# Batch 0's q, k, v one tile deeper, with the experts' second weights turned inside it

**Trace summary.** The page is one execution under the profiler, slowest core; times in us unless marked ns, Lnnn a source line. Parts: engine busy times, 40 slices in busy tenths (PEclk is TensorE's granted clock), DMA queues, the critical chain, the costliest instruction groups (busy, mean ns, idle before and its releaser), DMA issues.

```text
span 1317.2 us, 38118 instructions
## 1 busy us (share of the span) xinstructions
PE 1268.1 (96%) x13420; PEld 978.2 (74%) x13420; DVE 1150.7 (87%) x2656; ACT 917.8 (70%) x1572; POOL 767.2 (58%) x663
## 2 busy tenths in 40 slices
PE   5699999999999999999999999999999999899997
PEld 2377777777777777777777777777777777788996
DVE  6799999999999999999999999999999888665443
ACT  4577777777777777777777777777777666556664
POOL 4555565757565665656665747574657453555444
PEclk8599999999999999999999999999999999999999
DMA  2422211212121122212111212121212011145542
GB/s 67 93 67 58 65 50 43 56 30 50 38 53 42 46 52 50 46 45 50 44 45 32 52 44 58 34 58 39 58 32 54 16 34 46 40 129 153 166 127 64
DMA packets 137754, 76.55 MB, mean 58 GB/s; under 512 B 93625, under 2 KB 131150, under 8 KB 137568
## 3 DMA queue, kind: packets, MB, share of 16 engines
q1 hardware_dynamic: 130944, 56.99, 19.1%
q0 software_dynamic: 6624, 17.12, 3.8%
HBM read 34.37 MB, written 19.18 MB: 41 GB/s over the span
## 4 chain that ended last, share of the span: by engine, by line
PE 79%; DVE 11%; issue 6%; POOL 1%; ACT 1%; DMA 0%; DVEq 0%; POOLq 0%; SPq 0%; ACTq 0%
PE ps_s L1202 27%; PE ps_o L1391 15%; PE ps_o L1394 14%; PE ps_s L1286 5%; DVE rest L1065 4%; PE ps_m L1318 4%; PE ps_m L1212 3%; PE ps_s L1274 3%; PE ps_s L1276 2%; PE ps_m L1362 2%; DVE qn L813 1%; PE ps_m L1214 1%; DVE ss L804 1%; DVE st L766 1%; DVE qs L831 1%
## 5 line engine op out<-in xcount | busy, mean ns | idle before, releaser
L665 ACT ACTIVATE probs<-ps_s 128x1024 f32<-128x1024 f32 x512 | 524.0, 1024 | 189.8 <-PE ps_s L1202 189.5
L1065 DVE TENSOR_TENSOR rest<-probs 128x1024 bf16<-128x1024 f32 x512 | 634.4, 1242 | 5.4 <-ACT probs L665 4.3
L1202 PE MATMUL ps_s<-q_T,k_T 128*128 128x512 f16 x2048 | 528.2, 381 | 5.7 <-issue 5.7
L1391 PE MATMUL ps_o<-v_hl,probs 128*128 128x129 bf16 x4096 | 520.6, 220 | 1.7 <-DVE rest L1065 0.7
L1394 PE MATMUL ps_o<-v_hl,rest 128*128 128x129 bf16 x4096 | 520.3, 220 | 0.0
L1391 PEld LDWEIGHTS ps_o<-v_hl,probs 128*128 128x128 bf16 x4096 | 401.4, 99 | 47.5 <-ACT o_raw L718 23.9
L1394 PEld LDWEIGHTS ps_o<-v_hl,rest 128*128 128x128 bf16 x4096 | 400.9, 98 | 13.8 <-issue 0.3
L507 POOL TENSOR_TENSOR o_sum<-o_raw 128x256 f32<-128x256 f32 x128 | 152.6, 1192 | 285.6 <-ACT o_raw L718 285.0
L1202 PEld LDWEIGHTS ps_s<-q_T,k_T 128*128 128x128 f16 x2048 | 180.0, 98 | 128.8 <-issue 8.8
L502 POOL TENSOR_TENSOR rq<-zz,power 128x10 f32<-128x10 f32 x64 | 163.1, 2549 | 33.7 <-DVE zz L806 33.3
L513 POOL TENSOR_TENSOR o_all<-o_sum,o_rin 128x256 f32<-128x256 f32 x128 | 101.8, 795 | 68.2 <-DVE o_rin L1073 36.5
(11 more groups left out here) (180 smaller groups left out, 1556.7 us busy)
## 6 DMA issues: line engine op xcount, KB each, us to landing
q_T<-routed_rows SPq DMA_DIRECT2D x71, 194.0 KB, 2.5
x_in<-in_L_attn_x_dram SPq DMA_DIRECT2D x64, 64.0 KB, 2.3
x_res<-in_L_attn_x_dram SPq DMA_DIRECT2D x64, 64.0 KB
pay<-mod_rows SPq DMA_DIRECT2D x64, 64.0 KB, 3.2
pj_in<-n_L_ffn_expert_proj_dram SPq DMA_DIRECT2D x8, 256.0 KB, 3.9
fc_sb<-in_L_ffn_expert_fc_dram SPq DMA_DIRECT2D x8, 256.0 KB, 4.0
routed_rows<-filler SPq DMA_DIRECT2D x8, 194.0 KB, 3.4
rows_f<-mod_rows SPq DMA_DIRECT2D x8, 192.0 KB, 3.5
```

What stands on the lines that cost most here:

```text
L665: a.activation(probs[:, k % RING, :], ps_s[:, k % 2, :, :].rearrange("p k n -> p (k n)"), ACT.Exp).then_inc(s_exp, 1)
L1065: v.tensor_tensor(rest[:, s % RING, :], pr, top(pr), ALU.subtract).then_inc(s_rest, 1)
L1202: last = te.matmul(ps_s[:, s2 % 2, jc, :], k_T[:, kp, part, ch * P:(ch + 1) * P], q_T[:, kp, half, h, :], start=(part == 0), stop=(part == 1))
L1391: te.matmul(o, top(probs[:, s1 % RING, :])[:, cols_], vv, start=(jj == 0 and jc == 0 and it % 2 == 0), stop=False, skip_group_check=True)
```

**Old kernel.**

| | before |
|---|---|
| median of 3 runs | 1320.17 us |
| profiled execution, its own time | 1318.95 us |
| its span in the trace | 1317.2 us |
| busy: TensorE, VectorE, ScalarE, GpSimd | 96%, 87%, 70%, 58% |
| chain that ended last, share by engine | PE 79%, DVE 11%, issue 6%, POOL 1%, ACT 1% |
| granted TensorE clock, mean | 0.983 |

**Reference program.**

```python
mod = (silu(c) @ wmod).reshape(8, 6, 1, -1)
sa, ca, ga, sb, cb, gb = mod[:, 0], ..., mod[:, 5]     # ga, gb: magnitude at least 0.25
h = layernorm(x) * (1 + ca) + sa
xn = layer_norm(h, norm_g)
q, (k, v) = xn @ Wq, split(xn @ Wkv)
q, k = l2norm(q * 16) * 4, l2norm(k) * 4
attn = softmax(einsum('bhid,bjd->bhij', q, k))
x = x + ga * layer_norm(einsum('bhij,bjd->bhid', attn, v) @ Wout, out_norm_g)
h = layernorm(x) * (1 + cb) + sb
e = argmax(softmax(h @ router_w.T))
x = x + gb * (square(relu(h @ expert_fc[e])) @ expert_proj[e].T)
```

**Patch.** In the first stage h, its transposed copy, q/k/v and the squares get two or four buffers (in memory that later stages use), the reciprocal root and what follows it run one tile later, and the first two transpositions stand ahead of the first product. The eight experts' second weights are loaded, transposed (now into `ps_o`) and copied in this stage, and in turns 0 to 7 no more. The products for the modulation move from tile 1 to tile 3, three small VectorE operations into turn 2, and the first two exponentials stand between the last tiles' parts.

```diff
+        h_fore = [h_a[:], o_sum[:].rearrange("p t d -> p (t d)")[:, 0:P]]
+        hT_fore = [hT_a[:], free[:, 0:P]]
+        qkv_fore = [qkv[:, 0, :], qkv[:, 1, :], free[:, P:P + WQ], free[:, P + WQ:P + 2 * WQ]]
+        sq_fore = [sq[:], free[:, P + 2 * WQ:P + 2 * WQ + NQK * DH]]
...
 # SyncE
+            def load_proj(e):
+                wait(sp, s_pj, e - 1)
+                sp.dma_start(pj_in[:, e % 2, :], proj[e]).then_inc(s_pw[e % 2], 16)
...
-                if t >= 2:
-                    turn_qk(t - 2, 0, t - 2, 0)
-            turn_qk(TB - 1, 0, TB - 1, 0)
+                if t >= 1:
+                    load_proj(t - 1)
+                if t >= 3:
+                    turn_qk(t - 3, 0, t - 3, 0)
+            for t in range(TB - 2, TB):
+                turn_qk(t, 0, t, 0)
...
                 if isinstance(b, int) and b == 0:
-                    wait(sp, s_pj, m - 1)
-                    sp.dma_start(pj_in[:, m % 2, :], proj[m]).then_inc(s_pw[m % 2], 16)
 # GpSimd
-                if t >= 1:
-                    rsqrt_qk(t - 1)
+                if t >= 2:
+                    rsqrt_qk(t - 2)
 # ScalarE
-            for t in range(TB + 1):
-                copy_hTa(t)
-                if t == TB:
-                    for k in range(LOOK):
-                        exp_scores(k - LOOK, k)
                 if t >= 2:
-                    high_v(t - 2, t % 2, 0, t - 2, 0)
-                    high_parts(t - 2, t - 2)
-                if t < TB:
-                    copy_qkv(t, t % 2)
-                    square_qk(t, t % 2)
...
+            copy_hT_fore(0)
+            copy_hT_fore(1)
+            for t in range(TB):
+                if t >= 2:
+                    copy_hT_fore(t)
+                if t >= 3:
+                    high_fore(t - 3)
+                copy_qkv(t, qkv_fore[t % 4], t - 3)
+                square_qk(t, sq_fore[t % 2], qkv_fore[t % 4], t - 1)
...
+                if t >= 2:
+                    copy_proj(t - 2)
+            copy_hT_fore(TB)
+            high_fore(TB - 3)
+            exp_scores(-2, 0)
+            high_fore(TB - 2)
+            exp_scores(-1, 1)
+            copy_proj(E - 2)
+            high_fore(TB - 1)
+            copy_proj(E - 1)
...
-                    if s == 4 and isinstance(b, int) and b == 0:
-                        wait(act, s_pj, m + 1)
-                        a.copy(pj_T[:, m, :, :], ps_m0[:].rearrange("p (j d) -> p j d", j=HC)).then_inc(s_pjc, 1)
 # VectorE
             for t in range(TB + 1):
-                make_h(t, t, t // TB)
+                make_h(t, t, t // TB, h_fore[t % 2], t - 1)
                 stats_h(t)
+                if t >= 3:
+                    normed_fore(t - 3)
...
-                if t >= 2:
-                    normed_qk(t - 2, t % 2)
-                    low_v(t - 2, t % 2, 0, t - 2)
-                if t >= 1:
-                    variance_h(t - 1)
-                    squared_norms(t - 1)
-                if t >= 2:
-                    low_parts(t - 2, t - 2)
+                if t >= 2:
+                    norms_fore(t - 2)
+                if t >= 3:
+                    low_parts(t - 3, t - 3)
...
+            normed_fore(TB - 2)
+            norms_fore(TB - 1)
+            low_parts(TB - 2, TB - 2)
+            normed_fore(TB - 1)
 # TensorE
+            turn_h_fore(0)
+            turn_h_fore(1)
+            pe.wait_ge(s_wf, 1)
+            for t in range(TB):
+                if t >= 2:
+                    turn_h_fore(t)
                 wait(pe, s_qcp, t)
-                turn_h(t)
...
+                project(t, hT_fore[t % 2])
+                if t == 3:
...
+                if t >= 2:
+                    turn_proj(t - 2)
+            pe.wait_ge(s_modcp, 1)
+            pe.wait_ge(s_rcp, 1)
+            scores(-1, 1, TB - 1, NS - 2)
+            turn_h_fore(TB)
+            scores(-1, 1, TB - 1, NS - 1)
+            turn_proj(E - 2)
+            turn_proj(E - 1)
...
-                    if s == 3 and isinstance(b, int) and b == 0:
-                        wait(pe, s_pw[m % 2], 16 * (m // 2 + 1))
-                        wait(pe, s_qcp, t + 1)
-                        wait(pe, s_y, r1 + 1)
-                        for j in range(HC):
-                            last = te.transpose(ps_m0[:, j * P:(j + 1) * P], pj_in[:, m % 2, j * P:(j + 1) * P], ident[:])
-                        last.then_inc(s_pj, 1)
```

More of the change, by code:

```diff
@@ L176, in build @@
         tok_i = sb("tok_i", [P, 4, 1], U32)
+        free = o_all[:].rearrange("p a t n -> p (a t n)")
+        WQ = INNER + 2 * DH
+        h_fore = [h_a[:], o_sum[:].rearrange("p t d -> p (t d)")[:, 0:P]]
+        hT_fore = [hT_a[:], free[:, 0:P]]
+        qkv_fore = [qkv[:, 0, :], qkv[:, 1, :], free[:, P:P + WQ], free[:, P + WQ:P + 2 * WQ]]
+        sq_fore = [sq[:], free[:, P + 2 * WQ:P + 2 * WQ + NQK * DH]]
+        mv_fore = free[:, 2 * P + 4 * WQ:2 * P + 4 * WQ + 2 * (TB + 1)].rearrange("p (t k) -> p t k", k=2)
         ps_s = pb("ps_s", [P, 2, 2, HALF])
@@ L402, in _ @@
                     sp.dma_start(x_in[:, t % 2, :], x_t[t + 2]).then_inc(s_xin[t % 2], 16)
-                if t == 4:
+                if t == 5:
                     sp.wait_ge(s_modf, 4)
@@ L603, in _ @@
                     fill_past(t - 2)
+            rsqrt_qk(TB - 1)
             fill_past(PR - 1)
@@ L624, in copy_hTa, with copy_hT_fore, copy_qkv, square_qk @@
                 a.copy(hT_a[:], ps_m0[:, 0:P]).then_inc(s_hT, 1)
-            def copy_qkv(t, k):
+            def copy_hT_fore(t):
+                wait(act, s_ja, t + 1)
+                wait(act, s_jkv, t - 1)
+                a.copy(hT_fore[t % 2], ps_o[:, 0, 0:P]).then_inc(s_hT, 1)
+            def copy_qkv(t, to, used):
                 wait(act, s_jq, t + 1)
-                wait(act, s_qn, t - 1)
-                wait(act, s_vst, t - 1)
-                a.copy(qkv[:, k, 0:INNER], ps_m0[:, 0:INNER]).then_inc(s_qcp, 1)
+                wait(act, s_qn, used)
+                wait(act, s_vst, used)
+                a.copy(to[:, 0:INNER], ps_m0[:, 0:INNER]).then_inc(s_qcp, 1)
                 wait(act, s_jkv, t + 1)
-                a.copy(qkv[:, k, INNER:INNER + 2 * DH], ps_m1[:, 0:2 * DH]).then_inc(s_kvcp, 1)
-            def square_qk(t, k):
+                a.copy(to[:, INNER:WQ], ps_m1[:, 0:2 * DH]).then_inc(s_kvcp, 1)
+            def square_qk(t, to, qkv_t, used):
                 wait(act, s_kvcp, t + 1)
                 wait(act, s_qcp, t + 1)
-                wait(act, s_ss, t)
-                a.activation(sq[:], qkv[:, k, 0:NQK * DH], ACT.Square, scale=0.25).then_inc(s_sq, 1)
-            def high_v(t, k, par, m, v_free):
+                wait(act, s_ss, used)
+                a.activation(to, qkv_t[:, 0:NQK * DH], ACT.Square, scale=0.25).then_inc(s_sq, 1)
+            def high_v(t, qkv_t, par, m, v_free):
                 wait(act, s_rq, t + 1)
@@ L647, in high_v @@
                 wait(act, s_ones, 1)
-                a.activation(v_hl[:, par, m, 0:DH], qkv[:, k, NQK * DH:(NQK + 1) * DH], ACT.Copy,
+                a.activation(v_hl[:, par, m, 0:DH], qkv_t[:, NQK * DH:(NQK + 1) * DH], ACT.Copy,
                              scale=rq[:, NQK:NQK + 1]).then_inc(s_vhi, 1)
@@ L666, in exp_scores, with high_fore, copy_proj @@
                              ACT.Exp).then_inc(s_exp, 1)
-            for t in range(TB + 1):
-                copy_hTa(t)
-                if t == TB:
-                    for k in range(LOOK):
-                        exp_scores(k - LOOK, k)
-                if t >= 2:
-                    high_v(t - 2, t % 2, 0, t - 2, 0)
-                    high_parts(t - 2, t - 2)
-                if t < TB:
-                    copy_qkv(t, t % 2)
-                    square_qk(t, t % 2)
-                if t == 1:
+            def high_fore(t):
+                high_v(t, qkv_fore[t % 4], 0, t, 0)
+                high_parts(t, t)
+            def copy_proj(e):
+                wait(act, s_pj, e + 1)
+                a.copy(pj_T[:, e, :, :], ps_o[:, 1, :].rearrange("p (j d) -> p j d", j=HC)).then_inc(s_pjc, 1)
+            copy_hT_fore(0)
+            copy_hT_fore(1)
+            for t in range(TB):
+                if t >= 2:
+                    copy_hT_fore(t)
[4 more added lines that the diff above has]
+                if t == 3:
                     act.wait_ge(s_modmm, 1)
@@ L682, in _ @@
                     act.wait_ge(s_rT, 1)
-                    a.copy(routerT[:], ps_o[:, 1, 0:E]).then_inc(s_rcp, 1)
-            high_v(TB - 1, (TB - 1) % 2, 0, TB - 1, 0)
-            high_parts(TB - 1, TB - 1)
+                    a.copy(routerT[:], ps_s[:, 1, 0, 0:E]).then_inc(s_rcp, 1)
+                if t >= 2:
[8 more added lines that the diff above has]
+            copy_proj(E - 1)
             def copy_hT(j):
@@ L728, in macro @@
                     if s == 3 and known(t, 0, NT):
-                        high_v(t, m % 2, 1 - par, m, NS * TB * b)
+                        high_v(t, qkv[:, m % 2, :], 1 - par, m, NS * TB * b)
```

(116 more changed lines are left out.)

**After the run.** About level: a run takes 0.4% less time than it did.

| | before | after |
|---|---|---|
| median of 10 runs each, same chip | 1320.24 us | 1314.97 us (1313.19 to 1318.55) |
| ratio, 95% interval | | 0.996 (0.995 to 0.997) |
| profiled execution, its own time | 1318.95 us | 1313.62 us |
| its span in the trace | 1317.2 us | 1311.9 us |
| granted TensorE clock, mean | 0.983 | 0.990 |

What follows compares the result with a forecast made beforehand. VectorE was taken to pace the first stage and TensorE to bound turns 0 to 7. From 1320.2 us, 3.6 us for the stage and 3.2 us for the turns gave about 1313.4 us, between 1309.5 and 1317.5.

Steps and rivals of the forecast that it cites:

- VectorE's pace in the first stage stays at 4.81 us a tile: Batch 0's q, k, v: VectorE sets the pace, 4.81 us a tile, and a deeper pipeline leaves it unchanged.
- takes back about half of 7.22 us of VectorE's idle time at the ends of the stage: First stage: of VectorE's waits of 1.92, 1.70 and 3.60 us, about half comes back, 3.6 us.
- each of turns 0 to 7 is shorter by about 0.4 us: Turns 0 to 7: TensorE bounds and loses four transpositions, 0.44 us; counted 0.4 us a turn, 3.2 us.
- VectorE becomes the next limit: Turns 0 to 7: VectorE, busy 19.35 of 20 us, limits next, so 0.4 us a turn is counted.
- The strongest way to no gain: First stage: low-clock TensorE and ScalarE loop exceeds 4.81 us, one us more for eight tiles, 1325 us; chance of slower 0.04.

**Why the prediction was right in its sum, and where its steps failed.**

The prediction was 1313.4 us, between 1309.5 and 1317.5, and 1314.97 us were measured, 5.3 us (0.4%) faster. The main cause of the gain is that the experts' second weights left turns 0 to 7: that move alone, in the old pipeline, took 4.0 us off (1315.97 against 1319.99 us, ratio 0.997, 0.9958 to 0.9983), and the deeper pipeline alone gave no difference that could be measured (ratio 1.0007, 0.9998 to 1.0016). The prediction's sum was 3.6 us from the first stage, in which q, k and v of batch 0 are made, and 3.2 us from the turns; the traces have 1.25 us and 4.83 us, and 0.8 us lost behind the last turn. That the sum is only 1.6 us off is in part luck: the stage gave 2.35 us less than counted, and the turns 1.6 us more.

- That VectorE's pace in the first stage stays at 4.81 us a tile: missed. It became 5.28 us. A deeper pipeline takes no VectorE work away, as the prediction said, but the new order put the multiplication by the norms too soon behind the squared norms. GpSimd's reciprocal root between them takes 1.96 us, and VectorE waited for it on most tiles. With that multiplication moved behind the centering of the next x, the pace was 4.81 to 4.88 us, the stage ended at 55.99 instead of 58.23 us, and the kernel took 1312.11 us.
- That the change takes back about half of 7.22 us of VectorE's idle time at the ends of the stage, 3.6 us: missed in size; it is 1.25 us. The wait of 3.60 us behind two exponentials of ScalarE did go, and 1.92 us at the start. In their place came a wait of 1.21 us at the start, a second wait of 1.25 us for the root at the end, where the pipeline drains one tile more, and the slower pace. With the multiplication moved, the stage gains 3.49 us (it ends at 55.99 instead of 59.48 us), close to the 3.6 of the prediction: the term failed by the pace.
- That each of turns 0 to 7 is shorter by about 0.4 us, since TensorE bounds and loses 0.44 us of transpositions: right for turns 4 to 6, which are 0.43 to 0.47 us shorter with TensorE busy all the time. That VectorE becomes the next limit came true at once in turn 1: VectorE and GpSimd bound it, with the centering of the output weights and a root of 2.89 us on the chain, and the turn became 0.34 us longer. From the first copy of the output accumulators in turn 0 to that in turn 7 the gain is 2.39 us.
- What the prediction had no term for: the first half of turn 0, from VectorE's first remainder of the attention to ScalarE's first copy of the output accumulators, became 2.44 us shorter, far more than the 0.4 us of one turn. Three costs stood in it. TensorE's low clock held the second scores 3.39 us behind the first, against 1.77 at the full clock: 1.6 us. The transpositions put the third scores 0.6 us later. And the ScalarE copy of the weights delayed that of the accumulators, which came 0.54 us behind the fifth scores before and 0.21 us after. They did not come off one by one: with the clock kept full by added products, in a kernel that was otherwise the one before, TensorE waited 0.93 us for the load of the weights, and that half took 10.94 us instead of 11.55; with the weights moved out, and nothing else, it took 9.07 us at the full clock.
- The strongest way to no gain, a loop of TensorE and ScalarE at the low clock longer than 4.81 us: it did not come. The loop that did come was that of VectorE and GpSimd. With the root's wait taken away the stage ran at 4.8 us a tile with all the experts' transpositions in it, also from 31.6 to 36.4 us, where the granted clock was at its lower level. In the changed kernel that level was granted in only part of the stage, from 30.8 to 41.0 and from 51.3 to 58.1 us; before the change, from 23.9 to 54.6 us and from 58.1 us on. (The record has the upper level at the start of the stage too, although TensorE's pair of 128x512 float32 products took 2.05 us at 6.65 us and 1.10 us at 16.34 us.)

The Trainium skill's page "Perfetto Trace Analysis", section "Optimization Strategy", says that a kernel can have several regimes with different contended engines, that these can be interleaved, and that one looks for the gaps on the engine that binds the regime at hand. The trace agrees: work of TensorE's and ScalarE's moved from turns that TensorE bounded into a stage that VectorE paced, and 4.0 us came from that alone. The Trainium skill's page "DMA: Bandwidth & Descriptors", section "Rules for kernel authors", says to issue a transfer early and to wait for it late. The trace agrees as well: the load of the first weights, issued inside turn 0, was waited for 0.93 us once nothing slower stood ahead of it, in the kernel with the added products.

What stays open is the 0.8 us behind the last turn. The clock was low there for 3.4 us in two traces of the changed kernel, in both kernels with only one of its parts and, for longer, in the ones with added products, and not in the trace before nor with the multiplication moved. But with the multiplication moved the stretch was 0.6 us longer than before as well, at the full clock, so the low clock is not shown to be the cause of all of it.

**What to carry to other kernels.**

Work that an engine with slack can do belongs into the stage that another engine paces; take its price in the old place from that place's bottleneck, engine by engine, since the next engine takes over after a few tenths of a microsecond. A deeper pipeline does not by itself give a producer on another engine its whole latency between issue and use: count the consumer's work between the two, here some 1.7 us of VectorE against 1.96 us of root. Moving one operation brought this kernel's stage 2.24 us more, without a further buffer. And look at the handover between stages, where one wait can hide behind another: here, at the start of turn 0, a low clock hid a load.

**What the runs showed of the hardware.**

Filling an idle gap of TensorE does not buy its price back by itself. In the kernel before, TensorE idled 5.71 us ahead of turn 0's scores, and the granted clock was at 1.2 GHz from 58.1 to 64.9 us. With 20 products of 128x512 added there, whose result nobody reads, TensorE still idled 2.3 us, and a low stretch of the clock came at 63.1 us, when it was at work again; with 28 the clock was full from 52.0 us until the experts took over. Neither kernel was faster (1322.93 against 1319.99 us and 1321.94 against 1321.14 us). With 28 the last turn's copy came 0.65 us earlier, but both kernels then had low stretches of nearly 7 us where the experts take over, and took 181.3 and 181.8 us behind the last turn instead of 178.0. Of these 3.3 and 3.8 us, 1.2 and 1.6 had come by 72 us behind the last copy; the rest came later, at the full clock, so that the low stretches are not the whole of it, and that the added products caused it is not shown.

The Trainium skill's page "TensorE: Matmul & The Clock Gate", section "What's actually happening", says that the throttled state is the default and that activity releases it; the traces agree for turn 0 (0.59 from 59.2 to 66.1 us behind the idle gap, 1.00 there behind the 28 added products).
